# A new interleaving of the steps of every later batch in a convolution-attention and expert kernel

**Trace summary.** The page is one execution under the profiler, slowest core; times in us unless marked ns, Lnnn a source line. Parts: engine busy times, 40 slices in busy tenths (PEclk is TensorE's granted clock), DMA queues, the critical chain, the costliest instruction groups (busy, mean ns, idle before and its releaser), DMA issues.

```text
span 3875.9 us, 50681 instructions
## 1 busy us (share of the span) xinstructions
PE 3317.2 (86%) x19118; PEld 1865.4 (48%) x19118; DVE 1993.9 (51%) x2716; ACT 1628.1 (42%) x2423; POOL 735.8 (19%) x806
## 2 busy tenths in 40 slices
PE   4897889898898988979888898888989888898987
PEld 2344453455535554355543545445454455535555
DVE  4744474354743557444573536735376444743531
ACT  1352426344263442724335352453525434264443
POOL 0000030221302222031220303103031120302226
PEclk7696999898898998989889897999989999898989
DMA  4011230423204141040412304123140332304224
GB/s 109 1 44 33 70 90 6 112 68 90 70 13 129 44 113 52 17 136 28 127 39 59 105 22 128 33 66 98 43 123 17 85 95 65 95 6 118 63 83 125
DMA packets 155390, 273.38 MB, mean 71 GB/s; under 512 B 27024, under 2 KB 29072, under 8 KB 155024
## 3 DMA queue, kind: packets, MB, share of 16 engines
q1 hardware_dynamic: 155152, 270.16, 25.3%
HBM read 153.14 MB, written 10.49 MB: 42 GB/s over the span
## 4 chain that ended last, share of the span: by engine, by line
PE 57%; DVE 17%; SPq 8%; issue 7%; ACT 7%; DMA 4%; POOL 1%; DVEq 0%; ACTq 0%; POOLq 0%
PE ps_two L781 10%; DVE tops L1147 10%; PE ps_acc L653 9%; SPq L506 7%; PE ps_acc L665 6%; PE ps_two L745 5%; PE ps_one L600 5%; PE ps_one L602 4%; PE ps_one L601 4%; ACT probs L952 3%; PE ps_acc L600 3%; DMA probs<-gates_dram 3%; PE ps_acc L602 2%; PE ps_acc L601 2%; PE ps_one L686 2%
## 5 line engine op out<-in xcount | busy, mean ns | idle before, releaser
L1147 DVE TENSOR_REDUCE tops<-ps_two 128x2 bf16<-128x1024 f32 (+3 forms) x896 | 959.6, 1111 | 220.9 <-PE ps_two L745 170.7
L952 ACT ACTIVATE probs<-ps_two 128x1024 f32<-128x1024 f32 (+3 forms) x896 | 790.7, 930 | 303.4 <-PE ps_two L781 170.9
L571 POOL TENSOR_TENSOR nat<-probs,nat 128x256 fp32r<-128x256 f32 x512 | 375.6, 736 | 1959.0 <-ACT nat L887 1633.3
L781 PE MATMUL ps_two<-stacks 97*128 97x512 f32 (+3 forms) x1792 | 601.9, 440 | 19.1 <-ACT probs L952 13.0
L745 PE MATMUL ps_two<-stacks 32*128 32x512 f32 (+3 forms) x1792 | 436.6, 517 | 160.8 <-DVE tops L1147 138.2
L781 PEld LDWEIGHTS ps_two<-stacks 97*128 97x128 f32 x1792 | 325.2, 202 | 354.4 <-issue 177.1
L653 PE MATMUL ps_acc<-probs,v_sb 128*32 128x512 f32 (+3 forms) x3584 | 454.9, 581 | 0.1
L887 ACT CAST nat<-probs 128x256 fp32r<-128x256 f32 x256 | 103.6, 405 | 834.4 <-DVE probs L1270 676.2
L745 PEld LDWEIGHTS ps_two<-stacks 32*128 32x128 f32 x1792 | 179.8, 210 | 414.7 <-DVE tops L1147 220.5
L1270 DVE SCALAR_TENSOR_TENSOR probs<-ps_one,probs 128x512 f32<-128x512 f32 x256 | 176.5, 689 | 373.1 <-DMA probs<-gates_dram 221.6
L665 PE MATMUL ps_acc<-probs,ones 128*32 128x512 f32 (+3 forms) x2944 | 354.3, 554 | 0.0
(11 more groups left out here) (144 smaller groups left out, 4457.4 us busy)
## 6 DMA issues: line engine op xcount, KB each, us to landing
stacks<-nat SPq DMA_DIRECT2D x780, 128.0 KB, 2.4
probs<-experts_dram SPq DMA_DIRECT2D x256, 256.0 KB, 2.9
probs<-gates_dram SPq DMA_DIRECT2D x512, 128.0 KB, 3.1
x_in<-x_in_dram SPq DMA_DIRECT2D x9, 1024.0 KB, 5.0
xt<-x_res SPq DMA_DIRECT2D x8, 512.0 KB, 3.2
out_dram<-x_res SPq DMA_DIRECT2D x8, 512.0 KB, 2.8
out_dram<-xt SPq DMA_DIRECT2D x8, 512.0 KB, 3.1
w_hi<-w_image SPq DMA_DIRECT2D x7, 512.0 KB, 4.6
```

What stands on the lines that cost most here:

```text
L571: pool.tensor_tensor(parts[:, 1, j % 2, :], expert_sb[:, j % RING, c:c + C], f(parts[:, 0, j % 2, :]), ALU.subtract).then_inc(lowered, 1)
L781: mm = pe.matmul(at[:, a:HALF], k_st[0:MID + 1, g, j, P * k:P * k + P], q_st[0:MID + 1, g, j, HALF * hf + a:HALF * hf + HALF], start=True, ...
L952: done(act.activation(probs[:, n % 2, per * i:per * i + per, a:HALF], acc[:, :, a:HALF], ACT.Exp, scale=SCALE), s + (i,))
L1147: done(dve.reduce_max(tops[:, kh, 2 * pr:2 * pr + 2, i], acc[:, :, 0:cols(st, i, kh)], AX_X), s)
```

**Timings so far.**

- median of 3 runs: 3872.51 us (3864.32 to 3882.72)
- the profiled execution: 3877.64 us, span 3875.9 us
- TensorE (PE) busy: 3317.2 us, 86%
- VectorE (DVE) busy: 1993.9 us, 51%
- ScalarE (ACT) busy: 1628.1 us, 42%
- GpSimd (POOL) busy: 735.8 us, 19%
- chain that ended last: PE 57%, DVE 17%, SPq 8%, issue 7%, ACT 7%, DMA 4%, POOL 1%
- mean granted TensorE clock: 0.893

**Computes.**

```python
x = _L0_conv_ref(x, ...)     # group norm, qkv, softmax(q k) v over 8 heads of 32, projection, + x
t = _to_tokens(x)
t = t + _L1_attn_ref(_ln_t(t), ...)     # the same with a causal mask
t = t + _L1_ffn_ref(_ln_t(t), ...)
x = _from_tokens(t, x)

# _L1_ffn_ref: 32 experts of 64, the best two of each token
sel = jax.nn.sigmoid(xt @ expert_sel.T)
sel_val, sel_idx = jax.lax.top_k(sel, TOP_K)
w = jnp.zeros((T, E)).at[jnp.arange(T)[:, None], sel_idx].add(sel_val)
h = jax.nn.relu(jnp.einsum('td,edh->teh', xt, keys))
out = jnp.einsum('teh,te,ehv->tv', h, w, values)
```

**Change tried.** The list of the body is sorted into three streams, each in its old order: `e` (up, dn, fetch, down, reload), `s` (top, row, peak, mix, norm) and `k` (all others). A pattern puts them together again: `s3` takes the next three steps of stream s. The other sections stay as they were.

```diff
+WEAVE = (
+    "s1 k8 s1 k2 e1 s3 k3 e1 k1 e1 s1 k3 s1 k1 e1 s1 e1 k4 s2 e2 k3 s2 e2 s2 e1 s2 e1 s2 e1 s4 e1 k2 s3 "
...
+    "k4 s3 k3 e1 s4 k1 s1 k1 e1 s3 e1 s2 k1 e1 s2 e3 s1 k1 s2 k1 e2 k2 s1 k1 s1 e1 k2 e5 k5 e1 s4 e1 s2 "
...
+    "s3 k1 s1 k1 s1 k3 s1 k2 s1 k1 s1 k1 s3 k1 s1 k1 s1 k1 s1 k2 s1 k4 s4 "
+)
+
+def woven(steps, pattern):
+    kinds = {"e": ("up", "dn", "fetch", "down", "reload"), "s": ("top", "row", "peak", "mix", "norm")}
+    kind = {name: k for k in kinds for name in kinds[k]}
+    streams = {k: [s for s in steps if kind.get(s[0], "k") == k] for k in "esk"}
+    out = []
+    for run in pattern.split():
+        n = int(run[1:])
+        out += streams[run[0]][:n]
+        streams[run[0]] = streams[run[0]][n:]
+    assert not any(streams.values())
+    return out
...
-    SECTIONS = {"first": plan.first(), "head": plan.batch(False), "body": plan.batch(True), "last": plan.last()}
+    SECTIONS = {"first": plan.first(), "head": plan.batch(False), "body": woven(plan.batch(True), WEAVE), "last": plan.last()}
```

**After the run.** Run time went down by 4.2%.

The changed kernel takes 3707.0 us (median of 4 runs, 3695.6 to 3726.5) beside 3870.0 us for the kernel before (3864.3 to 3882.7): a ratio of 0.958, 95% interval 0.9532 to 0.9628. That is 163 us less, far more than forecast. The profiled execution took 3703.79 us, its span is 3701.8 us, 174.1 us under the one before.

A forecast was written before the change was run, and what follows sets the result against it. TensorE was taken to set the pace, busy 86% of the span and idle mostly in single stalls. Gains of 7, 4 and 2 us a batch, 13 times 7, about 90 us, cut to six tenths, about 55, gave 3817 us, range 3760 to 3872.

The forecast's parts named there:

- the sum of the places: Seven of eight batches: the gains at fetches, batch start and projection pair, 13 us times 7, about 90 us before discount.
- the two fetches: Start of each expert half: more steps between fetch and first up hide about 2 of 3.5 and 5 of 6.5 us.
- the projection pair: Next-to-last projection pair of a batch: gains two expert steps as distance, about 2 us a batch.
- Direction and kind of cause: Seven of eight batches: moved steps shorten TensorE's single stalls, no work added; chance of faster by over 0.5% 0.72.
- The batch's start: Projection ending a batch moves ahead of one mix of about 6 us, its stacking transfers land earlier: some 4 us.
- sum of 13 us: Per batch: 7 us at the fetches, some 4 at the batch's start, about 2 at the next-to-last projection pair.
- The discount to six tenths: On the whole sum: moved work uncovers other waits and VectorE stands behind gate transfers, leaving about 55 us.
- The way to a slower kernel: At up 1: VectorE waits for gates, tops stop, two 4 us stalls a batch, about 3900 us; slower by over 0.5% 0.13.

**Why the prediction was right in direction and too small.**

The main cause: TensorE's order and that of the transfer queue left it waiting at a few places in each of seven batches, and it ran at the half clock behind many of these waits. The change took 116 us of idle time and 58 us of half-clock loss out of a 3876 us span. The largest single cause is loads of gate values that queued behind 8 us of stacking transfers: with only those loads issued first, and nothing else changed, the kernel went from 3880.6 to 3797.4 us.

The step that failed is the sum of the places. It put 49 of its 91 us on the two fetches, whose stretches gained nothing; it had the projection pair at 2 us a batch, which gave 7.7; two places, worth 10 us a batch, were not in it; and it priced each wait without the half clock behind it.

- **Direction and kind of cause held.** The forecast said that the stalls, not the work, would move, in single places of seven batches. The new order at four places alone (a batch's start, the last projections, the late `lnr`, the early query and key projection) gave 103 of 163 us.
- **The batch's start, 4 us, was right in its mechanism, and in its size partly by luck.** The forecast let the stacking transfers start one mix earlier and priced that mix at 6 us; it took 3.6 us. With the query and key projection one mix earlier alone the stretch gained 3.2 us (the wait of 5.4 us fell to 2.2 us). In the changed kernel, where a `top` also stands ahead of the first projection, it gained 5.6 us; the forecast did not count that.
- **The two fetches, 7 us a batch, failed.** The forecast let more work stand between the start of the expert loads (a `fetch`) and the first product that needs them, over half of the sum of 13 us. The waits did fall, from 3.7 to 2.9 and 6.4 to 2.5 us a batch, but the two stretches gained only -0.7 and 0.7 us. In the first, other waits took their place, 0.8 us more behind `nat`, the projections that VectorE evicts, and 1.4 us behind `tops`, the maxima that it takes. In the second a new wait of 1.7 us behind `act_lo`, the input of an attention's output projection, took part of it; idle time still fell by 2 us, but the time at the half clock rose by 3 us. With the old order put back there, waits of 43.5 us returned but idle time rose by only 12.8 us. What these places are worth in time stays open, 13 us by the ratios and 31 by the medians.
- **The projection pair, 2 us, was mis-sized by the most: it gained 7.7 us.** The forecast counted two more expert steps as distance ahead of a pair of query and key projections, and did not say which wait they cover. It was a wait for gate values: VectorE waited 11.2 us for them, TensorE 4.3 us behind VectorE, and again 5.0 us at the second pair. The distance did cover it in the changed kernel: VectorE's waits for gates there fell from 20.7 to 7.8 us a batch, to none with the loads issued first. The whole-span waits of TensorE had a line for it, 35.3 us behind the gating step; it went to 3.0 us and was not in the sum.
- **Two places were not in the sum at all:** a layer norm step near a batch's end (`lnr`) that now stands three steps later (4.8 us a batch in the traces; moved alone, 20 us in all), and the experts among the maxima of the first attention (5.1 us a batch; changed alone, 35 us in all). Among the waits before, 25.5 us stood behind `rstd` for the first and 25.6 us behind the `peak` before a `row` for the second.
- **The clock was left out.** Waits were priced by their own length. Where the late `lnr` took out 1.9 us of wait, a net 0.8 us of idle time and 4.55 us of busy time went in the batch looked at; in two other batches the same wait had no half clock behind it. The discount to six tenths, for waits that come back, was too mild for the fetches and wrong for the other places: in each of the four stretches that gained, the gain was larger than the idle time that went (7.7 beside 5.3 us at the projections).
- **The way to a slower kernel did not come.** The forecast feared that the second expert product (up 1), now close behind the first, would wait for gates; it waited 0.05 and 0.00 us a batch in the two halves.

The Trainium skill (TensorE: Matmul & The Clock Gate, Part 1) says that the throttled clock is the default state and that activity releases it. The trace agrees at the projections, where the clock fell to the half within both waits of TensorE, and did not fall in that stretch of any batch once the waits were gone. It leaves open why the 1.9 us before the `lnr` were followed by 10.2 us at the half clock in some batches and by none in others.

**What to carry to other kernels.**

Price a stall of TensorE by the stretch, not by the wait: read the granted clock of the window behind it, since the half clock that follows may cost more than the wait. Do it over several batches, for the same wait may be followed by none. Where an engine waits for a transfer, read what the issuing queue did before it: a small load behind a dozen issues can be moved ahead without touching any engine's order. When work is moved to cover one wait, look for what it covered before; sum the idle time of the whole stretch, not the one line that shrank.

**What the runs showed of the hardware that was not expected.**

One place showed the clock by itself. With the new order only among the first half's tops, the same stretch in two batches of one execution, 355 products each (columns as above):

```profile
3281.14:3371.88 90.74, 78.32 (x355) 47.32 (x354) 75.75 (x93) 24.51 (x45) 34.70 (x37) 0.91 0.24 70
1884.82:1981.67 96.85, 85.25 (x355) 51.30 (x354) 76.10 (x93) 24.50 (x45) 34.65 (x37) 0.82 0.22 66
```

The second has less idle time (11.6 beside 12.4 us) and is 6.1 us longer: busy time rose by 6.9 us at a granted clock of 0.82 instead of 0.91. Why one batch got the lower clock is not shown. The spread between runs goes the same way: the four runs of the changed kernel, 3695.6, 3703.8, 3710.2 and 3726.5 us, had mean clocks of 0.913, 0.909, 0.907 and 0.902.

Issuing was dear too: twelve transfers took 8.07 us of the queue, 0.67 us each, where one lands 2.4 us after its issue. The Trainium skill (DMA: Bandwidth & Descriptors, Issuing engines are not separate DMA queues) calls the sequencer's time to initiate a transfer usually small beside the transfer. Here it was 0.67 beside 2.4 us for one, but issues on one queue add up, and a load behind twelve of them stood behind their 8 us; moving two loads ahead was worth 80 us.
